# Graph layer on eight cores: four tiles of x loaded dense, their relu weighed in mid-kernel, row gathers opened after the fifth column chunk

## The chip, the cores and the metric

The kernel runs on the 8 cores of one Trainium2 chip, each core computing 512 of the 4096 output rows. No core talks to another. The metric is the device time of the slowest core, in microseconds (us). Three runs of the kernel before took 170.83, 169.97 and 167.76 us, a median of 169.97 us.

## The reference, cut to what matters

```
h   = relu(layernorm(x))                    # x: 4096 x 256, one mean and variance per row, eps 1e-5
A   = adj + eye(4096)                       # adj: 0/1, some 0.2% ones, denser at low row and column numbers
deg = A.sum(axis=1);  dinv = rsqrt(deg)     # 0 where deg is 0
A   = A * dinv[:, None] * dinv[None, :]
hw  = concat(h[:2048] @ weightr, h[2048:] @ weightd)
out = x + leaky_relu(A @ hw + bias, 0.01)
```

For its 512 output rows a core needs h of every node that one of them is joined to, and the degree of such a node, which is the sum of its whole row of adj (4096 floats).

## The kernel before, in words

**Tiles.** The 3584 nodes of the other cores are 28 tiles of 128 nodes (one node on each partition), the core's own 512 nodes are 4 more. The host only reorders rows. `adjT` holds, for every tile, the 512 columns that link its nodes to the core's outputs. Tiles 0 to 13 use one weight matrix, tiles 14 to 27 the other. The nodes of tiles 26 and 27 are the 256 with the lowest numbers, those with the most links.

**Loads.** SyncE's queue brings x of the own rows, the own columns, then seven chunks of four tiles of columns (1 MB each), then the weights. VectorE reduces each chunk to one value per node (`find_needed`) and writes the number of the row to fetch, or one out of bounds where no output needs the node. GpSimd then issues one indirect gather per tile out of `table`, whose rows are x and the node's row of adj side by side (256 + 4096 floats, 17,408 bytes). Rows out of bounds are skipped. The gathers go to a ring of six slots. GpSimd opens the ring when column chunk `OPEN_AT` is in, and reuses a slot once ScalarE and VectorE have both read the tile in it. Tile 27 comes as three parts.

**Work per tile** (each engine's program is written out by hand, so order is program order). ScalarE sums 2176 of the 4096 adj columns (`sum_tile`, L260). VectorE, in `take_tile`, takes the statistics of x (L363), sums the other 1920 columns (L349), makes relu of x minus its mean into one of 8 buffers `g` (L355). For each pair of tiles VectorE and ScalarE then form the scale (degree and variance, an inverse, a root, one correction step), ScalarE scales `g` by it (L281), and TensorE adds `g`-transposed times `adjT` to `z_ps`, in two halves of 13 or 14 tiles (L550). In program order VectorE runs all seven `find_needed` ahead of tile 0.

**The end of the program.** After tile 18 TensorE weighs the first half: `z_sb` times the first weight matrix plus the bias, into `y_ps` (`weigh_first`). The second half, tiles 14 to 25, is weighed after tile 25 (`weigh_second`). Tiles 26 and 27 (`DIRECT`) go another way, to need less after their degrees: their relu is turned by TensorE (`turn_direct`, L598), copied by ScalarE (L286), multiplied by the weights (`weigh_direct`, L605), and VectorE scales that product out of PSUM (`scale_direct`, L407) before TensorE adds it through the columns, straight to the outputs (`add_direct`, L614). For this GpSimd multiplies the columns of the direct tiles by `dinv_row` (L243), after it has issued the last gather. Then each of four output blocks is copied, made leaky, added to x and written out.

## Time and profile before

| | |
|---|---|
| three runs | 170.83, 169.97, 167.76 us |
| the profiled execution | 168.98 us |
| its span on the slowest core (core 3) | 167.1 us |
| spans of all cores, 0 to 7 | 164.0, 164.7, 164.6, 167.1, 164.7, 160.7, 164.6, 164.2 us |
| mean granted TensorE clock of the cores | 0.899 to 0.921 of full speed |
| TensorE busy, core 3 | 113.7 us (68%) |
| VectorE busy | 112.1 us (67%) |
| ScalarE busy | 87.5 us (52%) |
| GpSimd busy | 50.7 us (30%) |
| moved by DMA | 45.77 MB, mean 274 GB/s |
| share of DMA in the chain that ended last | 64% |

Times inside the trace count from the first instruction of a core, and the span ends with its last. The profiled execution's 168.98 us stands 1.9 us above the longest span. No compute engine is busy for over 68% of the span, so it has to be read stage by stage.

### The profile page before, as it was taken

To read this page: it belongs to the slowest core of one execution; us is meant where nothing else is said; L and a number is where in the kernel's file an instruction comes from. 1 tells how busy PE (TensorE), PEld (TensorE's weight loads), DVE (VectorE), ACT (ScalarE), POOL (GpSimd) and SP (SyncE) were. 2 spreads that over 40 slices of the span, in tenths; PEclk is the share of its full clock that TensorE was granted. 3 is DMA by queue.
4 is the path that set the end of the run, shared out by engine and by line. 5 is a ranking of instruction groups with operands and counts; after the bars stand their busy time and mean duration, and the time that the engine had idled before them with its cause. 6 is when DMAs were issued, how large, how long until landed. Compare 5 with 4: busy or idle time off the path is not lost.

```text
span 167.1 us, 1192 instructions; the slowest of 8 cores (160.7 to 167.1 us)
## 1 busy us (share of the span) xinstructions
PE 113.7 (68%) x266; PEld 44.8 (27%) x266; DVE 112.1 (67%) x346; ACT 87.5 (52%) x115; POOL 50.7 (30%) x46
## 2 busy tenths in 40 slices
PE   0004999997292399395992495409899999399850
PEld 0000111221012133041440232103334554148730
DVE  0599992432299999998736565566878951868154
ACT  8992000135056995769636656566576562654140
POOL 8990571000007536063322213104229300000022
PEclk9999999999967559999599659965999999999997
DMA  4999999999986999999999999999999996300003
GB/s 134 254 278 318 324 354 326 323 329 338 342 301 183 304 296 308 342 363 340 302 298 329 346 342 338 333 338 317 346 350 325 343 330 281 127 23 6 0 0 126
DMA packets 6137, 45.77 MB, mean 274 GB/s; under 512 B 2228, under 2 KB 2485, under 8 KB 3054
## 3 DMA queue, kind: packets, MB, share of 16 engines
q0 software_dynamic: 4256, 35.73, 63.8%
q1 hardware_dynamic: 1874, 9.96, 19.2%
q14 instruction: 5, 0.04, 0.2%
q8 instruction: 2, 0.03, 0.1%
HBM read 71.83 MB, written 0.52 MB: 433 GB/s over the span
## 4 chain that ended last, share of the span: by engine, by line
DMA 64%; DVE 15%; ACT 7%; PE 7%; SPq 3%; issue 3%; POOLq 0%; POOL 0%; DVEq 0%
DMA slots<-table,fetch 41%; DMA adjT<-columns 23%; ACT slots L260 5%; DVE slots L349 4%; SPq L195 2%; PE z_ps L550 2%; DVE g L355 1%; DVE stats L363 1%; DVE most L340 1%; DVE own_rows L531 1%; PE z_ps L576 1%; PE y_ps L576 1%; PE y_ps L614 1%; ACT g L281 1%; DVE own_rows L535 1%
## 5 line engine op out<-in xcount | busy, mean ns | idle before, releaser
L260 ACT ACTIVATE slots<-slots 128x2176 f32<-128x2176 f32 (+3 forms) x30 | 56.6, 1888 | 58.4 <-DMA slots<-table,fetch 58.4
L550 PE MATMUL z_ps<-adjT,g 128*128 128x512 f32 x104 | 56.1, 691 | 26.6 <-ACT g L281 26.6
L231 POOL DMA_INDIRECT slots<-table,fetch x27 | 30.4, 1126 | 77.2 <-ACT slots L260 65.9
L541 PE MATMUL deg_ps<-adjT,ones 128*1 128x512 f32 x64 | 31.1, 648 | 19.0 <-DVE adjT L444 14.8
L550 PEld LDWEIGHTS z_ps<-adjT,g 128*128 128x128 f32 x104 | 22.0, 219 | 58.3 <-ACT g L281 34.2
L349 DVE SCALAR_TENSOR_TENSOR slots<-slots 128x960 f32<-128x960 f32 (+3 forms) x30 | 32.4, 1078 | 0.0
L340 DVE TENSOR_REDUCE most<-adjT 128x4 f32<-128x2048 f32 x7 | 16.0, 2282 | 13.7 <-DMA adjT<-columns 13.7
L363 DVE BATCH_NORM_STATS2 stats<-slots 128x6 f32<-128x256 f32 x27 | 11.4, 424 | 19.0 <-DMA slots<-table,fetch 18.9
L541 PEld LDWEIGHTS deg_ps<-adjT,ones 128*1 128x1 f32 x64 | 5.5, 88 | 43.6 <-issue 38.5
L355 DVE TENSOR_SCALAR g<-slots,meanvar 128x256 f32<-128x256 f32 x28 | 13.0, 463 | 1.0
L281 ACT ACTIVATE g<-g,c 128x256 f32<-128x256 f32 x26 | 11.7, 496 | 3.1 <-DVE c L394 3.1
L255 ACT ACTIVATE slots<-ones 128x4352 f32<-128x4352 f32 x3 | 11.2, 3813 | 0.0
L248 POOL TENSOR_TENSOR own_rows<-own_rows,xs 128x256 f32<-128x256 f32 x2 | 1.8, 916 | 31.0 <-DVE own_rows L531 31.0
L219 POOL MEMSET slots<- 128x4352 f32 x3 | 11.0, 3714 | 0.0
L572 PE MATMUL z_ps<-adjT,own_rows 128*128 128x512 f32 x16 | 8.6, 663 | 0.0
L456 DVE TENSOR_SCALAR own_rows<-xs,meanvar 128x256 f32<-128x256 f32 x4 | 5.9, 1536 | 0.0
L260 ACT ACTIVATION_READ_ACCUMULATOR slots<-slots 128x1 f32 x30 | 5.6, 186 | 0.0
L449 DVE BATCH_NORM_STATS2 stats<-xs 128x6 f32<-128x256 f32 x4 | 1.4, 416 | 5.9 <-DMA xs<-x_own 5.9
L236 POOL DMA_INDIRECT slots<-last,fetch x3 | 4.0, 1320 | 4.1 <-ACT slots L260 3.6
L454 DVE TENSOR_SCALAR own_in<-meanvar 128x4 f32<-128x4 f32 x1 | 5.1, 5072 | 0.0
L572 PEld LDWEIGHTS z_ps<-adjT,own_rows 128*128 128x128 f32 x16 | 3.6, 227 | 4.9 <-issue 4.9
L273 ACT ACTIVATE root<-inverse 128x2 f32<-128x2 f32 (+1 forms) x15 | 2.9, 192 | 3.8 <-DVE inverse L377 3.8
(72 smaller groups left out, 87.4 us busy)
## 6 DMA issues: line engine op xcount, KB each, us to landing
adjT<-columns SPq DMA_DIRECT2D x7, 1024.0 KB, 22.6
adjT<-own_columns SPq DMA_DIRECT2D x1, 1024.0 KB, 8.5
xs<-x_own SPq DMA_DIRECT2D x1, 512.0 KB, 5.2
w_sb<-weights SPq DMA_DIRECT2D x1, 512.0 KB
slots<-table,fetch POOLq DMA_INDIRECT x27, 21.2
out<-own_rows SPq DMA_DIRECT2D x1, 256.0 KB, 2.1
out<-own_rows SPq DMA_DIRECT2D x2, 128.0 KB, 1.9
slots<-last,fetch POOLq DMA_INDIRECT x3, 25.8
```

The source lines that it names most:

```text
L219: nc.gpsimd.memset(slots[:, s, :], 0.0).then_inc(slot_cleared[s], 1)
L231: nc.gpsimd.indirect_dma_start(out=slots[:, t % RING, :], out_offset=None, in_=table[:, :], in_offset=at, bounds_check=LAST * P - 1, oob_i ...
L255: nc.scalar.activation(slots[:, s, :], ones[:, 0:1].broadcast_to([P, ROW]), ACT.Copy, scale=0.0).then_inc(slot_cleared[s], 1)
L260: nc.scalar.activation(cols, cols, ACT.Copy, accum_out=sum_act[:, at:at + 1]).then_inc(act_summed, 1)
L281: nc.scalar.activation(g[:, t % BUFS, :], g[:, t % BUFS, :], ACT.Copy, scale=c[:, t:t + 1]).then_inc(g_ready, 1)
L340: step(nc.vector.tensor_reduce(most[:, s], adjT[:, s, :], AX_X, ALU.max, apply_absolute_value=True))
L349: return mark(nc.vector.scalar_tensor_tensor(out=left, in0=left, scalar=0.0, in1=right, op0=ALU.add, op1=ALU.add, accum_out=sum_dve[:, at: ...
L355: return nc.vector.tensor_scalar(g[:, t % BUFS, :], x_rows(t), meanvar[:, t, 0:1], 0.0, ALU.subtract, ALU.max)
L363: read = mark(nc.vector.bn_stats(stats[:, t, :], x_rows(t)))
L541: ins = pe.matmul(colsum_ps, ones[:, 0:1], adjT[:, t, :], start=(first and t == t0), stop=(last and t == t1 - 1))
L550: ins = pe.matmul(z_ps[:, half, k, :], g[:, t % BUFS, k * P:(k + 1) * P], adjT[:, t, :], start=first, stop=last)
L572: pe.matmul(z_ps[:, o // OWN_HALF, k, :], g_own[:, o, k * P:(k + 1) * P], adjT[:, OTHERS + o, :], start=False, stop=False)
```

## The change

The change has these parts.

- `DIRECT` grows from two tiles to four, 24 to 27. Their x comes in one dense load `x_direct` (128 x 4 x 256 floats, 0.52 MB) into a buffer of its own, `direct`, issued on SyncE's queue ahead of the own columns. Their gathers bring only the adj row (16,384 bytes), tile 27 still in three parts.
- Their statistics and relu (`norm_direct`) are made by VectorE between `find_needed(4)` and `find_needed(5)`. TensorE turns and weighs the four in turn after tiles 4, 6, 8, 10 and 12, and ScalarE copies the turned relu and, new, the weighed product back to `direct` (at its tiles 10, 12, 14, 16 and 18).
- `scale_direct` multiplies the product in SBUF. `add_direct(0)` now stands ahead of `weigh_second`, the other three behind it. Tile 23 is the last that goes through `z_ps`.
- GpSimd multiplies four tiles of columns by `dinv_row`, not two. For direct tiles ScalarE sums 1536 columns and VectorE 2560.
- Gathers open at column chunk 4, not 1. `find_needed(6)` moves behind tile 0. TensorE's column sums begin with chunk 0, the own tiles' come after chunk 1.

```
 OWN_HALF = OWN_TILES // 2
 ROW = C + N
 LAST = OTHERS - 1
-DIRECT = (OTHERS - 2, OTHERS - 1)
+DIRECT = tuple(range(OTHERS - 4, OTHERS))
...
 CHUNK = 4
 OTHER_CHUNKS = OTHERS // CHUNK
-OPEN_AT = 1
+MASKS_FIRST = 6
+NORM_DIRECT_AFTER = 4
+OWN_COLUMNS_AFTER = 1
+OPEN_AT = 4
 RING = 6
 BUFS = 8
 LAGGING = 9
 ACT_COLS = 2176
 LAST_PARTS = [(0, 2048), (2048, 3328), (3328, 4096)]
-LAST_ACT = [1152, 576, 256]
+DIRECT_ACT_COLS = 1536
+LAST_ACT = [768, 512, 256]
 DEG_ROW_AT = 2
 OWN_DEGREES_AT = 4
...
+TURN_AFTER = 4
...
         def _(sp):
             sp.dma_start(xs[:], x_own).then_inc(x_in, 16)
+            sp.dma_start(direct[:], x_direct).then_inc(x_direct_in, 16)
             sp.dma_start(adjT[:, OTHERS:, :], own_columns).then_inc(own_columns_in, 16)
...
                 at = bass.IndirectOffsetOnAxis(ap=fetch[:, t:t + 1], axis=0)
-                if t < LAST:
+                if t < DIRECT[0]:
                     nc.gpsimd.indirect_dma_start(
                         out=slots[:, t % RING, :], out_offset=None, in_=table[:, :], in_offset=at,
-                        bounds_check=LAST * P - 1, oob_is_err=False).then_inc(got[t % RING], 16)
+                        bounds_check=DIRECT[0] * P - 1, oob_is_err=False).then_inc(got[t % RING], 16)
+                elif t < LAST:
+                    nc.gpsimd.indirect_dma_start(
+                        out=slots[:, t % RING, C:ROW], out_offset=None, in_=direct_rows[:, :], in_offset=at,
+                        bounds_check=(LAST - DIRECT[0]) * P - 1, oob_is_err=False).then_inc(got[t % RING], 16)
...
             def sum_tile(t):
                 act.wait_ge(got[t % RING], arrived(t))
-                sum_columns(t, 0, ACT_COLS, t)
+                sum_columns(t, 0, ACT_COLS if t < DIRECT[0] else DIRECT_ACT_COLS, t)
...
+            def direct_roots(n):
+                take_roots(PAIRS + n + 1, DIRECT[n], DIRECT[n] + 1)
+
             def copy_turned(n):
                 act.wait_ge(relu_turn_made, n + 1)
-                nc.scalar.copy(relu_turned[:, n, :], turned_block).then_inc(relu_turned_ready, 1)
+                nc.scalar.copy(relu_turned[:], turned_block).then_inc(relu_turned_ready, 1)
+
+            def copy_weighed(n):
+                act.wait_ge(weighed, n + 1)
+                nc.scalar.copy(direct[:, n, :], weighed_block).then_inc(weighed_copied, 1)
...
+                if not odd and 0 <= n - 1 < len(DIRECT):
+                    copy_weighed(n - 1)
+                if not odd and 0 <= n < len(DIRECT):
+                    copy_turned(n)
 
             sum_tile(DIRECT[0])
-            copy_turned(0)
+            direct_roots(0)
+            sum_tile(DIRECT[1])
+            direct_roots(1)
+            sum_tile(DIRECT[2])
             sum_last(0)
-            take_roots(PAIRS + 1, DIRECT[0], DIRECT[0] + 1)
+            direct_roots(2)
             sum_last(1)
-            copy_turned(1)
             sum_last(2)
-            take_roots(PAIRS + 2, LAST, LAST + 1)
+            direct_roots(3)
 
...
             def scales_of_pair(u):
                 make_scales(u + 1, 2 * u, 2 * u + 2).then_inc(c_ready, 1)
 
+            def norm_direct():
+                dve.wait_ge(x_direct_in, 16)
+                for n, t in enumerate(DIRECT):
+                    ins = nc.vector.bn_stats(stats[:, t, :], direct[:, n, :])
+                step(ins)
+                for t in DIRECT:
+                    ins = nc.vector.bn_aggr(meanvar[:, t, :], stats[:, t, :])
+                step(ins)
+                for t in DIRECT:
+                    mark(add_eps(t))
+                for n, t in enumerate(DIRECT):
+                    nc.vector.tensor_scalar(direct[:, n, :], direct[:, n, :], meanvar[:, t, 0:1], 0.0, ALU.subtract,
+                                            ALU.max).then_inc(direct_relu, 1)
+
+            def sum_direct(t):
+                dve.wait_ge(got[t % RING], arrived(t))
+                sum_columns(t, DIRECT_ACT_COLS, N, t)
+
+            def invert_direct(n):
+                take_degrees(DIRECT[n], DIRECT[n] + 1)
+
             def scale_direct(n):
                 t = DIRECT[n]
                 step(make_scales(PAIRS + n + 1, t, t + 1))
-                dve.wait_ge(weighed, n + 1)
-                nc.vector.tensor_scalar(g[:, t % BUFS, :], weighed_block, c[:, t:t + 1], None,
+                dve.wait_ge(weighed_copied, n + 1)
+                nc.vector.tensor_scalar(direct[:, n, :], direct[:, n, :], c[:, t:t + 1], None,
                                         ALU.mult).then_inc(direct_ready, 1)
 
             def sum_last(n):
                 dve.wait_ge(got_last[n], 16)
                 a, b = LAST_PARTS[n]
-                return sum_columns(LAST, a + LAST_ACT[n], b, LAST + n)
-
-            def take_last():
-                dve.wait_ge(got_last[0], 16)
-                read = mark(nc.vector.bn_stats(stats[:, LAST, :], x_rows(LAST)))
-                sum_last(0)
-                dve.wait_ge(dve_step, read)
-                step(nc.vector.bn_aggr(meanvar[:, LAST, :], stats[:, LAST, :]))
-                rectify(LAST).then_inc(direct_relu, 1)
-                mark(add_eps(LAST))
+                sum_columns(LAST, a + LAST_ACT[n], b, LAST + n)
 
             def add_last_sums(n):
...
             norm_own()
             dve.wait_ge(consts_ready, 1)
             add_self_loops()
-            for k in range(OTHER_CHUNKS):
+            for k in range(MASKS_FIRST):
                 find_needed(k)
+                if k == NORM_DIRECT_AFTER:
+                    norm_direct()
 
             for t in range(DIRECT[0]):
                 take_tile(t)
+                if MASKS_FIRST + t < OTHER_CHUNKS:
+                    find_needed(MASKS_FIRST + t)
                 v = t // 2
                 if t % 2 == 0:
                     if 0 <= v - 1 <= LAGGING:
                 if t == TAKE_FIRST_AT:
                     take_z(0)
 
-            take_tile(DIRECT[0])
+            sum_direct(DIRECT[0])
+            invert_direct(0)
+            scale_direct(0)
             take_z(1)
-            take_degrees(DIRECT[0], DIRECT[0] + 1)
-            take_last()
-            scale_direct(0)
+            sum_direct(DIRECT[1])
+            invert_direct(1)
+            scale_direct(1)
+            sum_direct(DIRECT[2])
+            invert_direct(2)
+            sum_last(0)
+            scale_direct(2)
+            add_last_sums(0)
+            sum_last(1)
             add_last_sums(1)
+            sum_last(2)
             add_last_sums(2)
             invert_degrees(slice(LAST, LAST + 1))
-            scale_direct(1)
+            scale_direct(3)
 
             for b in range(OWN_TILES):
...
-                    ins = pe.matmul(y_block(b), adjT[:, t, b * P:(b + 1) * P], g[:, t % BUFS, :],
+                    ins = pe.matmul(y_block(b), adjT[:, t, b * P:(b + 1) * P], direct[:, n, :],
...
                         ins.then_inc(y_made, 1)
 
             pe.wait_ge(consts_ready, 1)
-            pe.wait_ge(loops_added, OWN_TILES)
-            column_sums(OTHERS, TILES, True, False)
             for k in range(OTHER_CHUNKS):
                 pe.wait_ge(columns_in[k], 16)
-                ins = column_sums(k * CHUNK, (k + 1) * CHUNK, False, k == OTHER_CHUNKS - 1)
+                ins = column_sums(k * CHUNK, (k + 1) * CHUNK, k == 0, k == OTHER_CHUNKS - 1)
...
                     spread_dinv()
                 if t in OWN_ADDS_AFTER:
                     add_own(OWN_ADDS_AFTER.index(t))
+                n, odd = divmod(t - TURN_AFTER, 2)
+                if not odd and 0 <= n - 1 < len(DIRECT):
+                    weigh_direct(n - 1)
+                if not odd and 0 <= n < len(DIRECT):
+                    turn_direct(n)
                 if t == WEIGH_FIRST_AFTER:
                     weigh_first()
-            turn_direct(0)
-            weigh_direct(0)
+            add_direct(0)
             weigh_second()
-            add_direct(0)
-            turn_direct(1)
-            weigh_direct(1)
-            add_direct(1)
+            for n in range(1, len(DIRECT)):
+                add_direct(n)
```

TensorE's program from the last tiles of `z_ps` (behind `weigh_first`) to its end. Before:

```order
L550 MATMUL z_ps<-adjT,g 128x512 x14
L598 MATMUL deg_ps<-ident,g 128x128 x2
L605 MATMUL list_ps<-w_sb,relu_turned 128x256 x2
L576 MATMUL y_ps<-w_sb,z_sb 128x256 x2
L576 MATMUL z_ps<-w_sb,z_sb 128x256 x2
L576 MATMUL y_ps<-w_sb,z_sb 128x256 x2
L576 MATMUL z_ps<-w_sb,z_sb 128x256 x2
L614 MATMUL y_ps<-g,adjT 128x256 x2
L614 MATMUL z_ps<-g,adjT 128x256 x2
L598 MATMUL deg_ps<-ident,g 128x128 x2
L605 MATMUL list_ps<-w_sb,relu_turned 128x256 x2
L614 MATMUL y_ps<-g,adjT 128x256 x2
```

Now:

```order
L599 MATMUL z_ps<-adjT,g 128x512 x10
L665 MATMUL y_ps<-direct,adjT 128x256 x2
L665 MATMUL z_ps<-direct,adjT 128x256 x2
L625 MATMUL y_ps<-w_sb,z_sb 128x256 x2
L625 MATMUL z_ps<-w_sb,z_sb 128x256 x2
L625 MATMUL y_ps<-w_sb,z_sb 128x256 x2
L625 MATMUL z_ps<-w_sb,z_sb 128x256 x2
L665 MATMUL y_ps<-direct,adjT 128x256 x2
L665 MATMUL z_ps<-direct,adjT 128x256 x2
L665 MATMUL y_ps<-direct,adjT 128x256 x2
L665 MATMUL z_ps<-direct,adjT 128x256 x2
L665 MATMUL y_ps<-direct,adjT 128x256 x2
```

The second half of the last tile's outputs follows in both. Fourteen matrix products of 512 columns (seven tiles) have become ten (five tiles), no turning and no weighing of a relu is left between them and the end, and four tiles, not two, are added by `add_direct`.

VectorE's program from the last sum of a tile with x in its slot to the first product of the end, before:

```order
L490 TENSOR_TENSOR z_sb<-z_ps,dinv_row 128x512 x2
L384 SCALAR_TENSOR_TENSOR degree<-sum_dve,sum_act 128x1
L374 SCALAR_TENSOR_TENSOR product<-degree,spread 128x1
L376 RECIPROCAL inverse<-product 128x1
L377 SCALAR_TENSOR_TENSOR inverse<-degree,inverse 128x1
L417 BN_STATS stats<-slots 128x6
L349 SCALAR_TENSOR_TENSOR slots,sum_dve<-slots 128x448
L420 BN_AGGR meanvar<-stats 128x2
L355 TENSOR_SCALAR g<-slots,meanvar 128x256
L359 TENSOR_SCALAR spread<-meanvar 128x1
L391 TENSOR_TENSOR square<-root 128x1
```

Now, from the second half's `z_sb` to the third direct tile's degree:

```order
L526 TENSOR_TENSOR z_sb<-z_ps,dinv_row 128x512 x2
L380 SCALAR_TENSOR_TENSOR slots,sum_dve<-slots 128x1280
L412 SCALAR_TENSOR_TENSOR degree<-sum_dve,sum_act 128x1
L402 SCALAR_TENSOR_TENSOR product<-degree,spread 128x1
L404 RECIPROCAL inverse<-product 128x1
L405 SCALAR_TENSOR_TENSOR inverse<-degree,inverse 128x1
L419 TENSOR_TENSOR square<-root 128x1
L420 SCALAR_TENSOR_TENSOR square<-square,product 128x1
L422 SCALAR_TENSOR_TENSOR c<-square,root 128x1
L456 TENSOR_SCALAR direct<-direct,c 128x256
L380 SCALAR_TENSOR_TENSOR slots,sum_dve<-slots 128x1280
L412 SCALAR_TENSOR_TENSOR degree<-sum_dve,sum_act 128x1
```

The take of `z_sb` stands in both ahead of the last tiles' work. Behind it there stood one degree and the whole `take_last` with its x. Now two whole tiles' sums, and after them those of tile 27, stand behind it, none with statistics or a relu.

## Rows read from the trace of the kernel before

**Rows 1.** Spans and mean granted TensorE clock of two cores.
```profile
core 1: 164.7 us, clock 0.902
core 3: 167.1 us, clock 0.901
```
**Rows 2.** The chain that ended last, core 3: start us, us, what.
```profile
141.64 2.12 ACT slots L260 x2
...
145.95 3.70 PE z_ps L550 x8
...
160.45 0.69 PE y_ps L614 x2
```
**Rows 3.** The same chain on core 1, its last third.
```profile
117.00 6.34 PE z_ps L550 x8
...
135.23 12.02 PE z_ps L550 x28
147.25 0.46 PE deg_ps L598 x4
...
158.05 0.68 PE y_ps L614 x2
```
**Rows 4.** Timeline of core 3's end: start us, us, engine, line, operation, count [idle before].
```profile
134.69 8.75 PE L550 MATMUL z_ps<-adjT,g 128*128 128x512 f32 x20
...
145.87 1.14 DVE L349 SCALAR_TENSOR_TENSOR slots<-slots 128x960 f32<-128x960 f32 x1
...
148.93 1.45 DVE L490 TENSOR_TENSOR z_sb<-z_ps,dinv_row 128x512 f32<-128x512 f32 x2 [1.37 <-PE z_ps L550]
...
154.42 0.42 DVE L349 SCALAR_TENSOR_TENSOR slots<-slots 128x256 f32<-128x256 f32 x1
...
158.16 0.22 DVE L436 SCALAR_TENSOR_TENSOR degree<-sum_dve,degree,sum_act 128x1 f32<-128x1 f32 x1 [3.31 <-ACT slots L260]
...
159.82 0.48 DVE L407 TENSOR_SCALAR g<-list_ps,c 128x256 f32<-128x256 f32 x1
```
**Rows 5.** VectorE's relu (L355) and GpSimd's column multiplies, core 3.
```profile
L355 DVE TENSOR_SCALAR g<-slots,meanvar x28: 352/353/3432, 49.0 to 152.0; 128x256 f32<-128x256 f32 x28
...
128.53 2.51 POOL L243 TENSOR_TENSOR adjT<-adjT,dinv_row 128x512 f32<-128x512 f32 x2
```
**Rows 6.** From issue to landing of the last tile's three gathers, core 3.
```profile
126.53 1.98 POOL L236 DMA_INDIRECT slots<-last,fetch  x1 [0.27 <-issue]
DMA to landing us min/median/max: 24.2/25.8/26.1
```
**Rows 7.** Core 3 by stretches: busy us of PE, PEld, DVE, ACT, POOL, PEclk, DMA share, GB/s.
```profile
10.00:15.00 5.00, 0.16 (x1) 0.11 (x2) 4.97 (x10) 3.39 (x1) 2.83 (x1) 1.00 1.04 318
50.00:53.00 3.00, 1.10 (x9) 0.96 (x8) 2.93 (x10) 2.25 (x2) 2.19 (x2) 0.87 0.66 186
53.00:56.00 3.00, 0.00 (x0) 0.00 (x0) 2.82 (x13) 2.28 (x4) 1.63 (x2) 0.50 0.79 261
120.00:140.00 20.00, 20.00 (x56) 9.62 (x55) 14.17 (x42) 11.44 (x17) 6.88 (x6) 1.00 0.98 336
```
**Rows 8.** The same on core 1.
```profile
50.00:53.00 3.00, 0.00 (x0) 0.00 (x0) 2.78 (x14) 2.36 (x4) 1.38 (x2) 0.50 0.97 313
117.00:123.00 6.00, 6.00 (x8) 2.60 (x9) 5.29 (x22) 3.92 (x8) 2.45 (x3) 0.55 1.02 348
```
**Rows 9.** The timeline where gathers are first issued and first reissued, core 3.
```profile
18.36 1.18 POOL L231 DMA_INDIRECT slots<-table,fetch  x1 [5.53 <-DVE fetch L343]
...
44.74 2.29 DVE L340 TENSOR_REDUCE most<-adjT 128x4 f32<-128x2048 f32 x1 [6.02 <-DMA adjT<-columns]
...
50.28 1.42 POOL L231 DMA_INDIRECT slots<-table,fetch  x1 [24.45 <-ACT slots L260]
```
**Rows 10.** The page of core 3: GB/s in 40 slices, and the gathers' queue.
```profile
GB/s 134 254 278 318 324 354 326 323 329 338 342 301 183 304 296 308 342 363 340 302 298 329 346 342 338 333 338 317 346 350 325 343 330 281 127 23 6 0 0 126
...
q0 software_dynamic: 4256, 35.73, 63.8%
```

More of the change, by code:

```diff
@@ L60, in build_program @@
     nc = bacc.Bacc("TRN2", target_bir_lowering=False, num_devices=CORES)
-    table = nc.dram_tensor("table", [LAST * P, ROW], F32, kind="ExternalInput").ap()
-    last_parts = [nc.dram_tensor(f"last{n}", [P, b - a + (C if n == 0 else 0)], F32, kind="ExternalInput").ap()
+    table = nc.dram_tensor("table", [DIRECT[0] * P, ROW], F32, kind="ExternalInput").ap()
+    direct_rows = nc.dram_tensor("direct_rows", [(LAST - DIRECT[0]) * P, N], F32, kind="ExternalInput").ap()
+    last_parts = [nc.dram_tensor(f"last{n}", [P, b - a], F32, kind="ExternalInput").ap()
                   for n, (a, b) in enumerate(LAST_PARTS)]
+    x_direct = nc.dram_tensor("x_direct", [P, len(DIRECT), C], F32, kind="ExternalInput").ap()
     own_columns = nc.dram_tensor("own_columns", [P, OWN_TILES, OWN], F32, kind="ExternalInput").ap()
@@ L87, in build_program @@
         g = sb("g", [P, BUFS, C])
-        relu_turned = sb("relu_turned", [P, 2, KC * P])
+        direct = sb("direct", [P, len(DIRECT), C])
+        relu_turned = sb("relu_turned", [P, KC * P])
         w_sb = sb("w_sb", [P, 2, KC, C])
@@ L130, in build_program @@
         x_in = sem("x_in")
+        x_direct_in = sem("x_direct_in")
         consts_in = sem("consts_in")
@@ L236, in _ @@
                         nc.gpsimd.indirect_dma_start(
-                            out=slots[:, t % RING, 0 if n == 0 else C + a:C + b], out_offset=None,
-                            in_=last_parts[n][:, :], in_offset=at, bounds_check=P - 1,
-                            oob_is_err=False).then_inc(got_last[n], 16)
+                            out=slots[:, t % RING, C + a:C + b], out_offset=None, in_=last_parts[n][:, :],
+                            in_offset=at, bounds_check=P - 1, oob_is_err=False).then_inc(got_last[n], 16)
             pool.wait_ge(dinv_row_ready, 1)
@@ L366, in take_tile @@
                 step(nc.vector.bn_aggr(meanvar[:, t, :], stats[:, t, :]))
-                if t in DIRECT:
-                    rectify(t).then_inc(direct_relu, 1)
-                else:
-                    mark(rectify(t))
+                mark(rectify(t))
                 add_eps(t).then_inc(dve_taken, 1)
@@ L594, in turn_direct @@
             def turn_direct(n):
-                t = DIRECT[n]
                 pe.wait_ge(direct_relu, n + 1)
                 for k in range(KC):
-                    ins = pe.matmul(turned_block[:, k * P:(k + 1) * P], g[:, t % BUFS, k * P:(k + 1) * P], ident[:],
+                    ins = pe.matmul(turned_block[:, k * P:(k + 1) * P], direct[:, n, k * P:(k + 1) * P], ident[:],
                                     start=True, stop=True)
@@ L602, in weigh_direct @@
             def weigh_direct(n):
+                pe.wait_ge(consts_in, 32)
                 pe.wait_ge(relu_turned_ready, n + 1)
+                if n > 0:
+                    pe.wait_ge(weighed_copied, n)
                 for k in range(KC):
-                    ins = pe.matmul(weighed_block, relu_turned[:, n, k * P:(k + 1) * P], w_sb[:, 1, k, :],
+                    ins = pe.matmul(weighed_block, relu_turned[:, k * P:(k + 1) * P], w_sb[:, 1, k, :],
                                     start=(k == 0), stop=(k == KC - 1))
@@ L669, in other_nodes @@
     others = np.flatnonzero(owner() != core)
-    half, held = HALF * P, len(DIRECT) * P
-    return np.concatenate([dealt(others[half:], HALF), dealt(others[held:half], HALF - len(DIRECT)),
+    half, held = HALF * P, DENSE_TILES * P
+    return np.concatenate([dealt(others[half:], HALF), dealt(others[held:half], HALF - DENSE_TILES),
                            others[:held][::-1]])
@@ L684 @@
         adjT = columns[np.concatenate([others, own])].reshape(TILES, P, OWN).transpose(1, 0, 2)
-        most, last = others[:LAST * P], others[LAST * P:]
+        most, late, last = others[:DIRECT[0] * P], others[DIRECT[0] * P:LAST * P], others[LAST * P:]
+        held = others[DIRECT[0] * P:].reshape(len(DIRECT), P)
         in_map = {
             "table": np.concatenate([x[most], adj[most]], axis=1),
+            "direct_rows": adj[late],
+            "x_direct": np.ascontiguousarray(x[held].transpose(1, 0, 2)),
             "x_own": np.ascontiguousarray(x[own].reshape(OWN_TILES, P, C).transpose(1, 0, 2)),
@@ L693 @@
         for n, (a, b) in enumerate(LAST_PARTS):
-            part = adj[last, a:b]
-            in_map[f"last{n}"] = np.concatenate([x[last], part], axis=1) if n == 0 else np.ascontiguousarray(part)
+            in_map[f"last{n}"] = np.ascontiguousarray(adj[last, a:b])
         for k in range(OTHER_CHUNKS):
```

20 lines of the change are left out of this document (12 added, 8 removed).

## The prediction

> **What bounds the kernel now.** I read the spans of the cores first, then the chain that ended last, then the end of the timeline, then the DMA by stretches. Core 3 is slowest, but a second kind of core stands only 2.4 us behind it [rows 1], so both are worked out.
>
> On core 3 the chain leaves the DMA at tile 25, which ScalarE sums at 141.64. From 145.95 TensorE adds tiles 24 and 25 and then never rests, except for the copies of a turned relu and the last scale, until its last product begins at 160.45. The span of 167.1 ends 6.65 us later [rows 1, 2]. On core 1 there is no DMA in the last third: TensorE begins the pair 16 and 17 at 117.00 and has work owed all the way. Seven tiles from 135.23 end at 147.25, 1.72 us a tile, and the last product begins 10.8 us later, at 158.05, again 6.65 us before the end [rows 1, 3]. The reader is to see that the end is set by what TensorE and VectorE still owe once `z_ps` is complete, and that this hangs on when tile 20 landed, so on the stream of DMA before it. That stream moves 336 GB/s at a share of 0.98 in a full stretch, and has a hole at 50 to 56 us on core 3 (186 and 261 GB/s), which core 1 hasn't (313) [rows 7, 8].
>
> **The change, part by part.**
>
> The tail on TensorE. Tile 23 ends `z_ps`, so two tiles go: 147.25 - 2 x 1.72 = 143.8 on core 1 [rows 3], and 134.69 + 8.75 = 143.4 on core 3, where exactly tiles 19 to 23 are that row [rows 4]. Four direct tiles and the second weighing are then five pieces; a tile is 1.72, the weighing of four blocks at the rate of a tile and its double 3.46. They would be over their first four by 143.8 + 1.72 + 3.46 + 2 x 1.72 = 152.4. That isn't the end, because VectorE is later.
>
> The tail on VectorE, from the end of `z_ps`. The two `z_sb` products take 1.45 for both, the second 0.73 of it after TensorE's end. A sum of 2 x 960 columns takes 1.14 and of 2 x 256 takes 0.42, so 2 x 1280 takes 1.47, 2 x 640 0.81 and 2 x 384 0.55. From a degree's last sum to the product's scaling are 1.66 (158.16 to 159.82), ScalarE's root included [rows 4]. The scaling itself was 0.48 out of PSUM and is now SBUF to SBUF, for which the relu's median of 0.35 stands [rows 4, 5]. Then:
> - tile 25: 1.47 + 1.66 + 0.35 = 3.5
> - tile 26, with the first part of tile 27 inside it: 1.47 + 0.81 + 1.66 + 0.35 - 0.2 (the root runs beside the part's sum) = 4.1
> - the rest of tile 27: 0.25 + 0.55 + 0.25 + 0.42, then 1.66 + 0.35 = 3.5
> - signal to TensorE 0.14
>
> With 0.73 ahead that is 11.9 us (0.73 + 3.5 + 4.1 + 3.5 + 0.14). The last product begins at 155.7 on core 1 (158.05 before, 2.35 earlier) and at 155.3 on core 3 (160.45 before, 5.15 earlier). The spans become 162.35 and 161.95. So of 3.4 us that TensorE sheds on core 1, VectorE's two added tiles behind `take_z(1)` take back 1.1. The data is there: core 3's last gather was issued at 126.53 and landed 24.2 to 26.1 later, by 152.6 at the latest [rows 6], and VectorE wants that part at about 152.7. This cover is thin on core 3, and gone it costs what the landing is late.
>
> The stream of DMA. Three terms.
> - More bytes. The dense x is 0.52 MB. Saved is x of the rows that were gathered: 35.73 MB in rows of 17,408 bytes are 2050 of 3584, or 57% [rows 10], and more than that in the tiles of the lowest numbers, of which two are direct. Net between 0 and 0.22 MB, at 336 GB/s 0 to 0.7 us. I take 0.4, since the last tiles are fuller than the mean.
> - Later opening. Gathers were first issued at 18.36 [rows 9]. Ahead of the end of chunk 4 stand the own x and the dense x (0.52 MB each), the own columns and five chunks (1.05 each), 7.3 MB. The first three slices of 4.18 us (134, 254, 278 GB/s) bring 2.8 of them [rows 10], the rest at 318 takes 14.3 more: 26.8, and a first gather at 27.8. The columns run alone for 9.4 us longer, at 318 GB/s against 336 [rows 7], 5% of 9.4 us, 0.5. If they ran alone as well as the mix, 0. I take 0.3. The total is unchanged otherwise: columns that are in sooner leave the gathers the engines later.
> - The hole. On core 3 VectorE stood at chunk 6's reduction till 47.0 and the first slot was reissued at 50.28, after GpSimd had waited 24.45 us, when the six gathers had run dry [rows 9]. Now tile 0 is read before chunk 6, and the first six gathers begin 9 us later, so a slot is free with most of them in flight. The hole goes: 3 x (1 - 186/336) + 3 x (1 - 261/336) = 2.0 us on core 3, 3 x (1 - 313/336) = 0.2 on core 1 [rows 7, 8].
>
> Net on core 3: 1.3 earlier, 160.65. On core 1: 0.5 later, 162.85. Core 1's kind now ends last.
>
> At nothing I cost these. The turns (0.46 each [rows 3]), the weighings (two products of 256 columns, half of a tile's 1.72) and eight copies of 256 columns on ScalarE (under 0.5 each) are some 5 us of TensorE and 4 of ScalarE over eight tiles of mid-kernel, on engines that are busy 68% and 52% of the span. `norm_direct` (some 3.5 us of VectorE) lies beside the columns' arrival, where VectorE idled 6.0 before chunk 6 alone [rows 9]. If that cover failed, tile 0 would be taken later, still with gathers in flight. The wait of TensorE for a turned relu's copy is behind a pair's scaling on ScalarE, 0.4 us.
>
> GpSimd's multiplies grow from two (2.51 us) to four, 5.0. VectorE's relu, 0.353 at the median, took 3.43 once, and that one ended as GpSimd's last gather and multiplies did [rows 5]. It will take some 2.5 more. Free again at 128.53 + 5.0 = 133.5, it has tile 23's statistics, sum and relu ahead (some 2 us), the pair's scale (1.66), and ScalarE its product (under 1): ready near 138.2. TensorE, which works through tiles 19 to 22 first, wants it at 134.69 + 4 x 1.72 = 141.6 [rows 4]. So the sum holds nothing for it. The Trainium skill (SBUF — State Buffer, 🔬 SBUF: two separate sides) has GpSimd and VectorE share a port pair as an exclusive lock, where the loser fully blocks for the whole instruction. The trace agrees with its 3.43. By that rule alone, with no cover, the sum would be 2.5 us worse.
>
> **The sum.** 162.85 us of span, and the profiled execution stood 1.9 above its span: 164.7 against 168.98. The median of the three runs is 1.006 of that execution, so 165.7.
>
> **The rivals.**
> - *The stream runs ahead on all cores.* If opening late also smooths the later landings (core 1's 313 in 50 to 53 is below 336 too [rows 8]), the spans come 2 to 3 us sooner: 163.0. For: GpSimd's waits came in bursts of six. Against: core 1's share there was 0.97.
> - *A low clock in the last stretch.* Core 1's first pair took 6.34 where core 3's two tiles would take 3.7 [rows 2, 3], at a mean granted clock of 0.55 of full speed in 117 to 123, so nearly all of it at 1.2 GHz of 2.4 [rows 8]. If a low clock comes to lie over twice the work on one core, 2.6 more: 168.3.
> - *VectorE is held.* The multiplies fall beside tile 23 or later on some core and their cover is missing: 2.5 more, 168.2. This is what the port rule would make of it. Against it is the slack of 3.4 us.
> - *Slower than before: the gathers' own pace sets the stream.* If a gather queue can't move more than it did beside the columns, the bytes that it didn't move from 18.4 to 27.8 aren't made good, and tile 20 lands 9.4 later, less the hole. 165.7 + 9.4 = 175.1, and with 2 us of hole given back 173. It decides if the GB/s after the columns stays below 336 or the share in 18 to 28 us falls under 0.9. Against: the gathers alone moved 336 in 120 to 140 [rows 7].
> - *It does nothing.* The end hangs on something else on another core, and 169 to 170 stands.
>
> **How the numbers follow.** The forecast 0.48, ahead 0.21, low clock 0.13, held 0.07, slower 0.06, nothing 0.05. The forecast's own range is 164 to 167.5, as the DMA terms (0 to 1.2 against 0.2 to 2.0) move it. The 2% that a measurement of this kernel can tell from no change lies at 166.6 and 173.4. Of the forecast 0.36 is below 166.6, with 0.21 of the one ahead 0.57. The slower case is 0.06, and 0.37 remain. The range from 162.0 to 169.0 leaves out the slower case, the upper half of nothing, and the ends of the one ahead.
>
> **What would show it.** Right: no hole after 44 us on any core; `z_ps` complete near 143 to 144; the last product some 11.9 us behind it, with TensorE idle ahead of it and VectorE's chain unbroken from `take_z(1)`; no `DMA` wait there. Wrong: the first gather landing so late that VectorE idles ahead of tile 0 past 50; a wait for a landing inside the last 12 us; a relu of over 5 us with TensorE idle behind it.

## The result, and the profile after

The changed kernel took 166.86 us (median of five runs, 165.54 to 167.25) against 168.42 us for the kernel before (five runs). The ratio of the two is 0.988, with a 95% interval of 0.983 to 0.993. It is not quite the quotient of the two medians, because the ratios leave out slow runs, mostly such in which one die's cores show a lower granted clock and take longer. Timed again at the end of the study it was 0.985 (0.980 to 0.989). So the change is clear of no change, by 1.2 to 1.5%, but under the 2% that the prediction set as the line, and 2.5% was forecast. The median lies inside the range of 162.0 to 169.0.

The profiled execution took 166.01 us. These are its two slowest cores and its two fastest. The cores of before are in [rows 1] and in the table:

```profile
core 0: 164.2 us, clock 0.909
core 1: 163.9 us, clock 0.906
...
core 3: 159.0 us, clock 0.935
...
core 7: 158.7 us, clock 0.946
```

Core 3, the slowest before at 167.1, gained 8.1 us and is almost the fastest. Core 1 gained 0.8, and core 0 (164.0 before) lost 0.2. The slowest core of the eight gained 2.9. What a change is worth is thus not what it is worth on the core that was slowest. And half of core 3's gain is a matter of the one execution that was profiled before: in the runs of the kernel before that stand beside the experiments, core 3 took 163.0 us in the mean, level with core 4 (162.8), and in the five runs of the changed kernel 159.0.

The page's slices of the slowest core, now core 0, show no hole in the twelfth and thirteenth slice. On core 3 before, the GB/s fell to 183 there [rows 10]:

```profile
DMA  5999999999999999989999999999999995200003
GB/s 178 243 283 331 333 333 341 325 327 349 335 348 314 344 339 297 352 318 324 320 299 301 352 335 327 348 339 317 336 331 346 316 322 218 89 28 0 0 0 128
```

Core 3 alone, by stretches, against 186 and 261 GB/s in [rows 7] (busy us of PE, PEld, DVE, ACT, POOL, then PEclk, DMA share, GB/s):

```profile
50.00:53.00 3.00, 1.86 (x8) 1.78 (x8) 1.80 (x9) 1.72 (x4) 0.99 (x1) 0.50 1.00 337
53.00:56.00 3.00, 0.00 (x0) 0.00 (x0) 2.70 (x10) 3.00 (x4) 0.68 (x1) 0.50 0.99 331
```

The chain that ended last on core 1, in order of time (start us, us, what), to be laid beside [rows 3]:

```profile
95.16 21.63 DMA slots<-table,fetch
...
119.37 5.40 PE z_ps L599 x8
...
136.66 8.60 PE z_ps L599 x20
...
145.28 0.69 DVE z_sb L526
...
149.08 0.35 DVE direct L456
...
152.94 0.04 DVE direct L456
...
156.54 0.36 DVE direct L456
...
157.04 0.68 PE y_ps L665 x2
```

Five tiles take 8.60 us at the end of `z_ps`, where seven took 12.02. From there VectorE's chain to the last product is 157.04 - 145.28 = 11.8 us, forecast at 11.9. This part came as worked out. What did not come is its start: TensorE begins the pair 16 and 17 at 119.37, not at 117.00 as before and not at 117.5, which is that plus the 0.5 us of the forecast. What it hangs on is a DMA: tile 20 landed later, at 116.79. ScalarE sums it and then scales the pair. So `z_ps` is complete at 145.3, past the 143 to 144 that the prediction had named as a sign of being right. The low clock cost less than before: the pair took 5.40 us, not 6.34, at a granted clock of 0.68 of full speed in 119.4 to 124.8 us, against 0.58 before in 117.0 to 123.3. TensorE had been idle for 1.97 us ahead of it, and for 6.36 before.

VectorE's timeline at the end on core 0, with the GpSimd and ScalarE rows that bear on it (in brackets the idle time before and what ended it):

```profile
127.23 5.87 DVE L386 TENSOR_SCALAR g<-slots,meanvar 128x256 f32<-128x256 f32 x1
...
127.99 4.95 POOL L260 TENSOR_TENSOR adjT<-adjT,dinv_row 128x512 f32<-128x512 f32 x4
...
140.06 1.47 ACT L277 ACTIVATE slots<-slots 128x1536 f32<-128x1536 f32 x1
...
140.76 0.35 DVE L456 TENSOR_SCALAR direct<-direct,c 128x256 f32<-128x256 f32 x1
144.74 1.45 DVE L526 TENSOR_TENSOR z_sb<-z_ps,dinv_row 128x512 f32<-128x512 f32 x2 [3.63 <-PE z_ps L599]
146.11 1.48 DVE L380 SCALAR_TENSOR_TENSOR slots<-slots 128x1280 f32<-128x1280 f32 x1
```

GpSimd's four multiplies run from 127.99 for 4.95 us, and the relu behind them takes 5.87, 2.4 more than before, as forecast. TensorE works on through it without a gap. And VectorE idles for 3.63 us ahead of `z_sb` while tile 25 lies in its slot: ScalarE summed its part of it from 140.06.

### The profile page after: what moved, and what is told of

Read it like the earlier page. It is cut to its first block, busy times and chain, and to the rows that moved or that the text cites. A ratio compares the mean times of both kernels' runs of the same rounds, so it can differ in the third digit from the quotient of the medians.

```text
span 164.2 us, 1265 instructions; the slowest of 8 cores (158.7 to 164.2 us)
## 1 busy us (share of the span) xinstructions
PE 113.3 (69%) x290; PEld 49.7 (30%) x290; DVE 119.1 (73%) x355; ACT 85.7 (52%) x120; POOL 49.7 (30%) x49
## 4 chain that ended last, share of the span: by engine, by line
DMA 53%; PE 16%; DVE 13%; issue 5%; ACT 5%; POOL 3%; SPq 2%; POOLq 0%; DVEq 0%
DMA slots<-table,fetch 40%; DMA adjT<-columns 13%; PE z_ps L599 10%; DVE slots L380 4%; ACT slots L277 4%; POOL slots L245 3%; PE z_ps L621 2%; SPq L207 1%; PE z_ps L625 1%; PE y_ps L625 1%; DVE own_rows L580 1%; DVE own_rows L584 1%; PE y_ps L632 1%; PE z_ps L632 1%; DVE own_rows L514 1%
## 5 line engine op out<-in xcount | busy, mean ns | idle before, releaser
L277 ACT ACTIVATE slots<-slots 128x2176 f32<-128x2176 f32 (+4 forms) x30 | 54.6, 1821 | 54.8 <-DMA slots<-table,fetch 54.8
L599 PE MATMUL z_ps<-adjT,g 128*128 128x512 f32 x96 | 51.2, 681 | 21.2 <-ACT g L298 21.2
L245 POOL DMA_INDIRECT slots<-table,fetch x24 | 24.8, 1031 | 70.3 <-ACT slots L277 44.5
L599 PEld LDWEIGHTS z_ps<-adjT,g 128*128 128x128 f32 x96 | 20.0, 218 | 46.8 <-ACT g L298 26.3
L380 DVE SCALAR_TENSOR_TENSOR slots<-slots 128x960 f32<-128x960 f32 (+4 forms) x30 | 33.6, 1121 | 0.1
L492 DVE TENSOR_SCALAR own_rows<-xs,meanvar 128x256 f32<-128x256 f32 x4 | 7.4, 1922 | 0.0
L609 PE MATMUL deg_ps<-ones,deg_row 1*128 1x1 f32 x8 | 1.9, 350 | 7.8 <-ACT deg_row L328 7.8
L490 DVE TENSOR_SCALAR own_in<-meanvar 128x4 f32<-128x4 f32 x1 | 6.6, 6617 | 0.0
L665 PE MATMUL y_ps<-direct,adjT 128*128 128x256 f32 x16 | 4.3, 388 | 2.9 <-DVE direct L456 2.9
L249 POOL DMA_INDIRECT slots<-direct_rows,fetch x3 | 3.0, 985 | 10.1 <-ACT slots L277 10.1
```

The costliest lines, as they stand in the source:

```text
L245: nc.gpsimd.indirect_dma_start(out=slots[:, t % RING, :], out_offset=None, in_=table[:, :], in_offset=at, bounds_check=DIRECT[0] * P - 1, ...
L277: nc.scalar.activation(cols, cols, ACT.Copy, accum_out=sum_act[:, at:at + 1]).then_inc(act_summed, 1)
L380: return mark(nc.vector.scalar_tensor_tensor(out=left, in0=left, scalar=0.0, in1=right, op0=ALU.add, op1=ALU.add, accum_out=sum_dve[:, at: ...
L599: ins = pe.matmul(z_ps[:, half, k, :], g[:, t % BUFS, k * P:(k + 1) * P], adjT[:, t, :], start=first, stop=last)
```

## The experiments

All ratios are to the kernel before, run on the same chip in the same minutes, with 95% intervals. An interval is about half a per cent to either side, so a difference between two ratios is known to some 0.7%, or 1.2 us. The theories: the saving in the tail came in full and the opening gave little (A), or the opening gave what was forecast (B), or it cost time (C); and the dense load costs more than the forecast's 0.4 us.

**The opening undone, the search for chunk 6's rows left where it is.** `OPEN_AT = 4` becomes 1.

> The changed kernel with one number undone: gathers open at column chunk 1 again. The search for chunk 6's rows stays behind tile 0. Changed kernel 166.9 us, before 168.4 us. Theory A, the closed hole was worth little, because the last tiles hang on the DMA engine with the most rows and on a second hole at 70 to 80 us: 166.4 to 167.4 us. Theory B, as predicted, the late opening gives some 1 to 2 us back: 168 to 169 us here. Theory C, the late opening costs stream time: 165 us or less, and core 1's tile 20 is summed near 114.5 us instead of 116.8.

Measured: 0.990 (0.986 to 0.995). The changed kernel's own interval overlaps, so at most a few tenths of a per cent belong to the opening. That is inside A's range, and neither B nor C. But A's reason, that a closed hole is worth little, isn't tested by it, because the hole hardly came back: 296 and 302 GB/s in the two stretches of core 3, against 186 and 261 before. The trace shows why: with `find_needed(6)` behind tile 0, core 3's first slot was free early and reissued at 43.42, against 50.28 in [rows 9]. The second had to wait for chunk 6's search:

```profile
43.42 0.99 POOL L245 DMA_INDIRECT slots<-table,fetch  x1 [17.52 <-DVE spread L390]
51.22 1.42 POOL L245 DMA_INDIRECT slots<-table,fetch  x1 [6.81 <-DVE spread L390]
```

**The gathers' part alone on the kernel before.**

```diff
-OPEN_AT = 1
+OPEN_AT = 4
+MASKS_FIRST = 6
 ...
-            for k in range(OTHER_CHUNKS):
+            for k in range(MASKS_FIRST):
                 find_needed(k)
 ...
                 take_tile(t)
+                if MASKS_FIRST + t < OTHER_CHUNKS:
+                    find_needed(MASKS_FIRST + t)
```

> The kernel before with the gathers' part of the change alone: opened at column chunk 4, the search for chunk 6's rows behind tile 0, no dense x. Theory A (hole worth little): 168 to 169 us, no change to 168.4. Theory B (as predicted): 166.5 to 167.5 us, with core 3 gaining most. Theory C (late opening costs): 169.5 us or more. In all three the hole at 47 to 56 us should be gone and a dip at 70 to 80 us there if VectorE's work on the own tiles makes it.

Measured: 0.994 (0.990 to 0.998), 1.0 us. The hole is gone on core 3 (354 and 313 GB/s in the two stretches). From 168.4 that makes 167.4, just inside B's range. 2.0 us of hole on core 3 are worth 1.0 of the kernel's time, since the kernel's time is that of whichever core is last. The mean span of core 3 over the runs fell by 2.7 us (163.0 to 160.3), that of core 0 by 0.2. The dip at 70 to 80 us did not show on core 3 (346 GB/s), so it is not what takes the gain back.

**The tail alone.** `OPEN_AT = 1` and `MASKS_FIRST = 7` in the changed kernel.

> The changed kernel with both parts on the gathers' start undone: opened at column chunk 1, and all seven row searches ahead of tile 0. What is left is the dense x, the four direct tiles and their tail. All as ratio to the kernel before. The changed kernel was 0.988, the gathers' part alone 0.994. If the tail's 2.35 us came in full and the dense load cost only the 0.4 us that the prediction booked: 0.988. If the dense load takes most of it back (1.5 to 2 us, as its doubling cost 2.1): 0.994 to 1.000.

Measured: 0.999 (0.994 to 1.003). The dense x, the four direct tiles and the shorter tail together are worth nothing that can be measured, though the tail was forecast to end 2.35 us sooner. On core 3 the first slot was reissued 1.7 us later than before, and the hole was deeper:

```profile
51.98 1.42 POOL L245 DMA_INDIRECT slots<-table,fetch  x1 [25.86 <-DVE spread L390]
```

```profile
50.00:53.00 3.00, 2.33 (x12) 1.00 (x10) 2.93 (x11) 1.46 (x2) 1.01 (x1) 1.00 0.39 163
53.00:56.00 3.00, 0.22 (x2) 0.13 (x2) 2.82 (x13) 1.27 (x4) 1.94 (x3) 1.00 0.70 197
```

Its reduction of chunk 6 began at 46.45, where [rows 9] has 44.74: the columns of chunk 6 came 1.7 us later, as the 0.52 MB ahead of them take 1.55 at 336 GB/s, and what came after them was later too.

**The dense load doubled.**

```diff
             sp.dma_start(direct[:], x_direct).then_inc(x_direct_in, 16)
+            sp.dma_start(z_sb[:].rearrange("p k (a c) -> p (k a) c", a=2), x_direct).then_inc(spare_in, 16)
 ...
                 if half == 0:
+                    dve.wait_ge(spare_in, 16)
```

> The changed kernel with the dense x loaded a second time right behind the first, into a buffer that is free then (0.52 MB more on SyncE's queue, nothing else computed). If every byte ahead of the last tiles is paid at the stream's 336 GB/s: 1.6 us slower, about 168.4 us. If the bytes hide behind the slots' release and the later dip: 0 to 0.5 us slower, up to 167.4 us.

Measured: 1.0005 (0.996 to 1.005), 2.1 us above the first ratio of the changed kernel and 2.6 above the second. The bytes are paid in full, 1.55 us. Whether there is something on top lies within the intervals.

**No dense load.**

```diff
-            sp.dma_start(direct[:], x_direct).then_inc(x_direct_in, 16)
 ...
-                dve.wait_ge(x_direct_in, 16)
 ...
-                    ins = nc.vector.bn_stats(stats[:, t, :], direct[:, n, :])
+                    ins = nc.vector.bn_stats(stats[:, t, :], xs[:, n, :])
 ...
```

> The changed kernel without the dense load: the relu of the four direct tiles is made out of the own rows' x, which is loaded anyway, so 0.52 MB are left out and the values of four tiles are others. Every engine has the same instructions. Ratio to before. If 0.52 MB cost here what their doubling cost, 1.6 to 2.1 us: 0.975 to 0.979. If the first dense load is cheap (what the prediction booked, less what the shorter rows save) and only a second one is dear: 0.984 or more.

Measured: 0.977 (0.971 to 0.983), 1.3 to 1.8 us less than the changed kernel. At 336 GB/s 0.52 MB take 1.55. So by the middle values the first dense load is paid in full too. By the intervals this run alone allows anything from 0.1 to 3 us, and it is the doubled load beside it that makes the price firm. The shorter rows are still in place here, so this run doesn't say what they save.

**Rows as long as before for the direct tiles**, their x fetched and not read.

```diff
-                        out=slots[:, t % RING, C:ROW], out_offset=None, in_=direct_rows[:, :], in_offset=at,
+                        out=slots[:, t % RING, :], out_offset=None, in_=direct_rows[:, :], in_offset=at,
 ...
```

> The changed kernel with the shorter rows undone: the gathers of tiles 24 to 27 bring x beside the adj row again, 17,408 bytes (nothing reads that x), so 0.4 MB more in the last four tiles' gathers. Ratio to before; the changed kernel 0.988. If bytes count wherever they lie in the stream, as the prediction netted them against the dense load: 1.2 us more, 0.995. If only bytes ahead of tile 20's landing count, since the end hangs on engines from there: 0.986 to 0.991.

Measured: 0.984 (0.977 to 0.991), not slower than the changed kernel. The 1.2 us that the bytes would cost at the stream's rate (0.995) lie outside the interval. The trace has them: core 1 gathered 35.73 MB, against 35.32 in the changed kernel. So the 0.41 MB saved in the last four tiles are worth nothing that can be measured, while 0.52 MB ahead of the first tile cost 1.3 us or more.

**z_sb behind tile 25.**

```diff
             scale_direct(0)
-            take_z(1)
             sum_direct(DIRECT[1])
             invert_direct(1)
             scale_direct(1)
+            take_z(1)
```

> The changed kernel with one move: VectorE takes the second half's z_sb behind the whole of tile 25, not ahead of it. In the trace of the changed kernel VectorE waits 3.6 us idle for z_ps at 141.1 to 144.7 with tile 25 already landed, so its 3.5 us of tile 25 leave the chain of 11.8 us behind z_ps. TensorE then needs 1.7 + 3.5 + 3 x 1.7 us to begin tile 27. If VectorE's order is what ends the kernel: 2.5 to 3.3 us faster than the changed kernel, about 164 us. If the landing of the last parts ends it instead: at most 1.5 us faster, 165.4 us or more, with VectorE waiting for a DMA.

Measured: 0.971 (0.964 to 0.978), 2.3 to 2.8 us less than the changed kernel. On core 1 the end of the chain is TensorE's alone, from `z_ps` through every product without an idle stretch, and VectorE waits 1.27 us for it where it waited 3.63 on core 0 of the changed kernel:

```profile
134.87 8.58 PE z_ps L599 x20
143.45 0.86 PE y_ps L665 x4
...
151.22 0.86 PE z_ps L665 x4
152.08 0.45 PE y_ps L665 x2
```

The last product begins 8.6 us behind `z_ps`, not 11.8, and so it does on cores 0, 4 and 6. The expectation had 10.3, as it counted one direct tile too many ahead of the last. This bears out the reading of the tail: VectorE's order ended the changed kernel. Its 3.5 us of one tile gave 3.2 on these cores before TensorE's own work became the bound.

**TensorE's unhurried work ahead.**

```diff
-OWN_ADDS_AFTER = (4, 6, 17, 18)
+OWN_ADDS_AFTER = (4, 6, 14, 15)
-TAKE_FIRST_AT = 20
-WEIGH_FIRST_AFTER = 18
+TAKE_FIRST_AT = 17
+WEIGH_FIRST_AFTER = 15
```

> The changed kernel with TensorE's unhurried work moved ahead: the last two own tiles are added after tiles 14 and 15 (not 17 and 18), the first half is weighed after tile 15 (not 18), and VectorE makes its z_sb after tile 17 (not 20). In the trace of the changed kernel 5.4 + 17 us of such work stand between tile 20's sum and tile 19's product, and z_ps is complete at 145.5 though tile 23 was scaled at 137.7. If this backlog of TensorE ends the kernel: z_ps complete near 140, VectorE's chain 3.5 to 5.5 us sooner until the last parts' landing holds it, ratio 0.955 to 0.968. If the low clock only moves (the engine idles longer and its last pieces run at 1.2 GHz): 0.98 or more.

Measured: 0.968 (0.962 to 0.974), at the edge of what was expected if TensorE's backlog ends the kernel. (That backlog was 17.3 us from 119.37 to 136.66 on core 1, with the 5.4 of the pair in it, not beside it.) `z_ps` is complete at 140.9 on core 5, the slowest, and VectorE's chain starts from there. But what holds it there is new. The relu behind GpSimd's multiplies is now in the chain that ended last, on six of the eight cores:

```profile
124.18 5.88 DVE g L386
...
134.27 6.62 PE z_ps L599 x8
...
140.92 0.69 DVE z_sb L526
```

TensorE was idle for 4.73 us ahead of 134.27. The two tiles after that took 6.62 us, at a granted clock of 0.56 in 134.2 to 141, where two of the tiles at full speed take 3.44. So the low clock took back some 3.2 us of what was won on this core, beside the wait itself.

**Both.**

> The last one together with z_sb of the second half behind tile 25 (that move alone gave 0.971). If VectorE and TensorE both leave the end's chain, the landing of tile 27's parts (about 148 us in the changed kernel) ends it: 148 + 2.9 + 6.65 = 157.6 us of span against 164.2, ratio 0.95 to 0.96, with VectorE idle on a DMA ahead of the last sum. If z_sb behind tile 25 now delays the second weighing: no better than the last one.

Measured: 0.965 (0.960 to 0.970), no clear gain over either, and no DMA ends it. The landing was not the bound that I expected. The chain that ended last on its slowest core, core 4, runs through the relu that no chain of the changed kernel held, and so do those of all the others but core 2:

```profile
122.55 3.45 PE z_ps L599 x8
...
126.18 5.87 DVE g L386
132.05 0.06 DVE spread L390
```

That is VectorE's relu behind GpSimd's multiplies. TensorE's backlog, which had covered it, is gone.

**GpSimd's multiplies spread, in the changed kernel.**

```diff
+SCALE_COLUMNS_AFTER = (15, 17, 19, 21)
 ...
+                if t in SCALE_COLUMNS_AFTER:
+                    s = DIRECT[SCALE_COLUMNS_AFTER.index(t)]
+                    pool.wait_ge(dinv_row_ready, 1)
+                    nc.gpsimd.tensor_tensor(adjT[:, s, :], adjT[:, s, :], dinv_row[:],
+                                            ALU.mult).then_inc(columns_scaled, 1)
-            pool.wait_ge(dinv_row_ready, 1)
-            for t in DIRECT:
 ...
```

> The changed kernel with GpSimd's four column multiplies issued one by one behind the gathers of tiles 15, 17, 19 and 21, not all behind the last gather. VectorE's relu then never waits 5.9 us. If that wait is hidden behind TensorE's backlog, as the prediction had it: 0.985 to 0.991, no change to the changed kernel's 0.988. If it is on the path: 0.97 or less.

Measured: 0.980 (0.974 to 0.986), below the 0.985 that I had set, so the changed kernel was timed once more:

> The changed kernel itself, timed again beside the kernel before. It was 0.988 (0.983 to 0.993); the kernel with rows as long as before was 0.984, the one with GpSimd's multiplies spread 0.980, both timed later. If the change's own ratio is near 0.988 again, the spread multiplies did gain about 0.8%, by a way that the chain doesn't show. If it is 0.982 to 0.985, the three are one kernel within the spread between occasions, and the relu's wait of 5.9 us was hidden as the prediction had it.

It gave 0.985 (0.980 to 0.989). The intervals overlap by half, and the chain of the spread kernel's slowest core, core 6, has the same end as the changed one's. Whether the move is worth 0.5% here stays open. The 0.970 or less that was expected of a wait on the path lies outside the interval. The spread multiplies still hold the relu, only a little at a time and 30 to 50 us earlier (core 6):

```profile
83.64 2.20 DVE L387 TENSOR_SCALAR g<-slots,meanvar 128x256 f32<-128x256 f32 x1
...
84.39 1.28 POOL L261 TENSOR_TENSOR adjT<-adjT,dinv_row 128x512 f32<-128x512 f32 x1
```

Four such holds cost 7.4 us of VectorE on that core, where one of 5.87 cost 5.5. So the move doesn't save the hold, it takes it to where nobody waits for it.

**The same move on top of both.**

> The same move of GpSimd's multiplies on top of the kernel with TensorE's work ahead and z_sb behind tile 25 (0.965). There the chain that ended last ran through the relu of 5.86 us, so its cover is gone. If that wait now ends the kernel: 2 to 4 us less, 0.94 to 0.953, until the landing of tile 27's parts holds VectorE. If the multiplies only take VectorE's time elsewhere: 0.962 to 0.968.

Measured: 157.82 us, 0.948 (0.943 to 0.954), 1.7% below the kernel with the other two moves. So one move that gave no clear gain in one kernel is worth 2.8 us in another, because its cover went. In these 2.8 us is also the clock: in 134.2 to 141 us core 6 now has a granted clock of 1.00, where core 4 of the kernel without the move had 0.56. This is the fastest version, 9.2 us below the kernel before. On cores 4, 6 and 7 its chain now passes through the landing of the last tile's first part, which is what the two other moves were meant to reach. This is core 6:

```profile
116.75 2.12 ACT slots L278 x2
...
119.74 23.12 DMA slots<-last,fetch
142.88 0.94 ACT slots L278 x2
...
148.62 0.68 PE y_ps L666 x2
```

On core 2, the slowest at 156.1, the chain leaves the DMA at 129.05, with tile 23. On seven of the eight cores a gather that lands after 126 us is in it.

## Why the prediction was right, and where it was not

**Right: which engine ends the tail, and by how much.** VectorE's chain behind `z_ps` was 11.8 us against 11.9 summed from the rows of before, and the two tiles' less work of TensorE came out as 8.60 for 12.02. The first gather, forecast at 27.8, was issued at 27.70 on core 3. That VectorE takes back part of what TensorE sheds was seen as well. What wasn't drawn from it is that the order inside VectorE's list is a choice. `z_later` shows that it cost another 2.3 to 2.8 us.

**Right: the multiplies were hidden.** The prediction had VectorE held for 2.5 us longer behind TensorE's backlog. It was held 2.4 longer, at no cost that the trace shows: no core's chain holds it. Where the backlog was taken away the same hold was worth 2.8 us. The Trainium skill (SBUF — State Buffer, 🔬 SBUF: two separate sides) has GpSimd and VectorE share a port pair under an exclusive lock, which for certain VectorE operations is held for the whole instruction by whichever starts first. The traces agree that the relu stands still while the multiplies run. They differ in that its record begins 0.76 us ahead of the first multiply (127.23 against 127.99) and that it is held for four instructions, not for one, and here the measurement decides. What the hold costs is set by its cover.

**Wrong: the term "more bytes".** It netted 0.52 MB of dense x against the shorter rows of the last four tiles and booked 0.4 us. The two don't cancel, for they lie on two sides of the point on which the end hangs. From tile 20's landing on, the kernel is bound by what the engines owe. Bytes ahead of it shift everything, at 1.3 to 1.8 us for 0.52 MB (`no_dense`), and 2.1 to 2.6 for the same load a second time (`double_x`). Bytes behind it are free here: adding them back cost nothing that can be measured (`wide_rows`). The count of bytes was right: core 1 moved 45.89 MB against 45.77, the 0.1 MB more that 0.4 us stood for. The text had said itself that the end hangs on tile 20's landing, and then the sum was made over the whole stream. The term should have been 0.52 MB / 336 GB/s = 1.55 us. So it was mis-sized by 1.15 us.

**Half right: the hole.** It closed as forecast, on core 3 most. Alone, with the later opening, that gave 1.0 us of time (`before_open4`), not the 2.0 of core 3, as other cores end last then. The prediction gave two reasons, tile 0 read ahead of chunk 6 and the first gathers 9 us later, and did not part them. The move of the search does most of it: with the opening undone the stretches of core 3 keep 296 and 302 GB/s, and the kernel's time is the same within the measurement (`open1`). The parts don't add up simply either. The tail alone is 0.999, the gathers' part alone 0.994, both together 0.985 to 0.988. In the tail alone `norm_direct` and the dense load stand ahead of the search that delays the first slot, and the hole deepens. Together the search is out of the way. The parts' intervals are wide enough, though, that no run shows this to be the reason.

**Off: the base of the ratio.** In time the forecast of 165.7 us was 1.2 us short of the 166.86 measured, which is what the mis-sized term makes. The ratio was further off, 0.975 against 0.988, and the larger part of that is not in the sum. The forecast was set against 169.97 us, the median of three runs, and five runs have 168.42, against which 165.7 is 0.984. And of the 4.3 us that it took off the span (167.1 to 162.85), 2.4 were the distance of core 3 to core 1 in one execution. Other runs of the kernel before don't have this distance in the mean.

**Luck, and open: the rest.** On core 1 the pair 16 and 17 began 1.9 us later than forecast. The bytes account for 1.15 of it. The pair then took 0.9 us less than in [rows 3], at the better clock. Nobody had forecast that, and it hid as much of the miss. Some 0.7 us stay open. A sign of where they may lie is the stretch at 70 to 80 us. Core 1 moved 284 GB/s there in this trace, against 338 before, and 332 in the second trace of the changed kernel. But in the mean over the eight cores the two traces of the changed kernel have 286 and 303 GB/s against 316 before, mostly on cores 2, 6 and 7. By that, 10 us of the stretch would cost 0.4 to 1.0 us, an estimate. The kernels that open at chunk 1 have 311 (`open1`) and 316 (`tail_only`), the kernel before with the later opening 314. No run was made to tell what makes it.

## What to carry to other kernels

Find the event from which the engines alone decide the end, here the landing of tile 20, 47 us before it. Bytes ahead of that event cost their full time and bytes behind it nothing that could be measured, so a load that is exchanged for a later saving isn't a wash. The event moves with every other change: in the fastest version above a later landing is in most cores' chains, and no run tells what late bytes cost there. A wait that costs nothing costs nothing only as long as another engine's backlog covers it: when the backlog is cut, go through the covered waits again before concluding that the next bound is reached. Take the base of a ratio, and which core is slowest, from more than one execution. And when work is added behind a wait, look whether it could stand ahead of it.

## What the runs showed of the hardware

A VectorE relu of 128 x 256 floats takes 0.35 us alone. Where its record begins some 0.75 us ahead of a run of GpSimd multiplies, it ends some 0.15 us behind the last of them: 2.19 us with one multiply (`spread`), 3.43 with two (the kernel before), 5.87 with four. It is so on every core where it fell like this. It isn't the relu alone. On core 2 of the changed kernel a column sum, 1.14 us alone, took 6.12:

```profile
127.50 6.12 DVE L380 SCALAR_TENSOR_TENSOR slots<-slots 128x960 f32<-128x960 f32 x1
...
127.66 4.95 POOL L260 TENSOR_TENSOR adjT<-adjT,dinv_row 128x512 f32<-128x512 f32 x4
```

But the whole run isn't always lost. Where the relu began after the first multiply had begun, it took 1.14 us and ended while the others were still to run. This is core 2 of the changed kernel's second trace, and core 2 of the kernel before has the same with two multiplies:

```profile
125.44 5.02 POOL L260 TENSOR_TENSOR adjT<-adjT,dinv_row 128x512 f32<-128x512 f32 x4
...
125.74 1.14 DVE L386 TENSOR_SCALAR g<-slots,meanvar 128x256 f32<-128x256 f32 x1
```

So the same four multiplies held a relu of 0.35 us for 5.5 us or for 0.8, by which of the two began first, and the earlier start was the dearer one. Why that is so, no run tells.
